# Building an adjacency matrix from one-hot products: slices of 8 destinations instead of 16, and one operation for the keys of two units

## What was changed

A unit of work is still 16 destinations, but it is two halves of 8, each with two slots of 128 edges and a key of 25 x 8 = 200 columns. TensorE does four products of 200 columns for a unit, two accumulated in each half of a bank. VectorE makes the keys of two units (1600 elements) by one TENSOR_TENSOR instead of six TENSOR_SCALARs, and the rows of two units are 1024 elements instead of 768. The eviction reads and writes the same 400 elements in another order. The slice tables of the preparation are for 392 slices instead of 196, and the block counts are summed and evicted in two rounds.

```diff
-SW = 16
+SW = 8
+HALVES = 2
+UW = HALVES * SW
...
-KEY = 512
+KCOLS = NT * SW
+KEY = 256
...
-SLOTS = 3
-TURN_SLOTS = GROUP * SLOTS
+SLOTS = 2
+US = HALVES * SLOTS
+TURN_SLOTS = GROUP * US
...
# VectorE, hots(g)
-                if g >= DEEP:
-                    dve.wait_ge(sem("slice_full"), g - DEEP + (1 if b % 2 else 2))
+                if b % 2 == 0 and g >= DEEP:
+                    dve.wait_ge(sem("slice_full"), g - DEEP + 2)
...
-                for s in range(SLOTS):
-                    k = (b % DEEP) * SLOTS + s
-                    last = v.tensor_scalar(hot_key[k][:], iota_key[:], slot_key[:, g, s:s + 1], None, ALU.is_equal)
-                last.then_inc(sem("hots_full"), 1)
+                    v.tensor_tensor(hot_key[:, b % DEEP:b % DEEP + 2].rearrange("p d s (r two) -> p (d s) r two", two=2),
+                                    iota_key[:].rearrange("p (a r two) -> p a r two", a=1, two=2).broadcast_to([P, 2 * US, KCOLS // 2, 2]),
+                                    turn_key[:, b * US:(b + 2) * US, :].rearrange("p n (a two) -> p n a two", a=1)
+                                    .broadcast_to([P, 2 * US, KCOLS // 2, 2]), ALU.is_equal).then_inc(sem("hots_full"), 2)
# ScalarE, evict(g)
-                a.activation(staged(g // 2)[:, :, (b % 2) * SW:(b % 2 + 1) * SW], bank[2 + (g + i) % RING][:, 0:NT * SW].rearrange("p (q c) -> p q c", c=SW),
+                a.activation(staged(g // 2)[:, :, (b % 2) * UW:(b % 2 + 1) * UW].rearrange("p q (h c) -> p q h c", c=SW),
+                             bank[2 + (g + i) % RING][:, 0:HALVES * KCOLS].rearrange("p (h q c) -> p q h c", h=HALVES, c=SW),
                              ACT.Copy, saturate=False, accum_out=over[:, g:g + 1]).then_inc(sem("stage_full"), 1)
# TensorE, slice_sums(g)
-                for s in range(SLOTS):
-                    k = (b % DEEP) * SLOTS + s
-                    last = mm(bank[2 + (g + i) % RING][:, 0:NT * SW], hot_row[b // 2 % 2][:, b % 2, s, :], hot_key[k][:], start=s == 0, stop=s == SLOTS - 1)
+                for k in range(US):
+                    h = k // SLOTS
+                    last = mm(bank[2 + (g + i) % RING][:, h * KCOLS:(h + 1) * KCOLS], hot_row[b // 2 % 2][:, b % 2, k, :], hot_key[:, b % DEEP, k, :],
+                              start=k == 0, stop=True, skip_group_check=True)
# TensorE, preparation
+            block_sums(0)
...
             pe.wait_ge(sem("counted"), 2)
+            block_sums(1)
+            pe.wait_ge(sem("counted"), 4)
```

More of the change, by code:

```diff
@@ L41 @@
 DEEP = 4
-NSL = (NSL + GROUP - 1) // GROUP * GROUP
-TURNS = NSL // GROUP
+NSL = (NSL + HALVES * GROUP - 1) // (HALVES * GROUP) * (HALVES * GROUP)
+NU = NSL // HALVES
+TURNS = NU // GROUP
 ACOLS = NSL * SW
-KEY = 512
+KCOLS = NT * SW
+KEY = 256
 KEY_MID = NSL // 2 * KEY
@@ L60 @@
 RELU_AT = (14, 16, 17, 19, 20, 22, 23, 25, 26)
-TURN_COLS = GROUP * SW
+TURN_COLS = GROUP * UW
 FUSED_COL = [w * TURN_COLS for w in range(NW)]
@@ L191, in gnn_ffn @@
         xb = allocator(exact_scope)
-        exact_sum = xb("exact_sum", [P, NT * SW], F32)
-        exact_part = [xb(f"exact_part{i}", [P, NT * SW], F16) for i in range(2)]
+        exact_sum = xb("exact_sum", [P, KCOLS], F32)
+        exact_part = [xb(f"exact_part{i}", [P, KCOLS], F16) for i in range(2)]
         diag = xb("diag", [P, 2, CG, P], F32)
@@ L198, in gnn_ffn @@
         first_of = xb("first_of", [P, CG * P], F32)
[L199 to L202, removed]
+        bound_row = xb("bound_row", [1, 2 * SL_T * P], I32)
+        bound = xb("bound", [P, SL_T, 2], I32)
+        slice_id = xb("slice_id", [P, SL_T], F32)
+        bnd = xb("bnd", [P, SL_T, 2], F32)
         exact_end = used[0]
@@ L213, in gnn_ffn @@
         yb = allocator(early_scope)
-        early_stage = [yb(f"early_stage{p}", [P, NT, 2 * SW], F8) for p in range(AHEAD // 2)]
-        skip_to(yb, "to_gate_z", at_messages + 5 * DT * 1024)
+        early_stage = [yb(f"early_stage{p}", [P, NT, 2 * UW], F8) for p in range(AHEAD // 2)]
+        skip_to(yb, "to_gate_a", at_messages + 4 * DT * 1024)
         counted = yb("counted", [1, 2, 2, NSL], F32)
-        gap = yb("gap", [1, 2 * NSL], F32)
         early_end = used[0]
@@ L237, in gnn_ffn @@
         deg_key = bb("deg_key", [P, NSL * SLOTS, 2], F16)
-        deg_keyi = bb("deg_keyi", [P, NSL * SLOTS], I32)
-        deg_hot = bb("deg_hot", [P, GROUP, SLOTS, SW], F16)
-        iota_key = bb("iota_key", [P, NT * SW], F16)
+        turn_key = bb("turn_key", [P, TURN_SLOTS, 2], F16)
+        gap = bb("gap", [1, 2 * NSL], F32)
+        deg_hot = bb("deg_hot", [P, HALVES * GROUP, SLOTS, SW], F16)
+        iota_key = bb("iota_key", [P, KCOLS], F16)
         iota_row = bb("iota_row", [P, P], F16)
         slice_off = bb("slice_off", [P, NSL], F32)
[L243 to L246, removed]
+        hot_key = bb("hot_key", [P, DEEP, US, KCOLS], F16)
+        deg_keyi = hot_key[:, DEEP - 2:DEEP].rearrange("p d s k -> p (d s k)").bitcast(I32)[:, 0:NSL * SLOTS]
+        hot_row = [bb(f"hot_row{s}", [P, 2, US, P], F16) for s in range(2)]
+        stage = [bb(f"stage{i}", [P, NT, 2 * UW], F8) for i in range(2)]
+        over = bb("over", [P, NU], F32)
         fill_rows = bb("fill_rows", [P, TT, ROW], F32)
@@ L357, in gnn_ffn @@
         x_kept = [nc.dram_tensor(f"x_kept{i}", (P, DT * NPAD), F16, kind="Internal").ap() for i in range(2)]
-        bound_dram = nc.dram_tensor("bound_scratch", (2 * P, 2), I32, kind="Internal").ap()
+        bound_dram = nc.dram_tensor("bound_scratch", (SL_T * P, 2), I32, kind="Internal").ap()
         inputs = sem("inputs")
@@ L542, in _ @@
             pool.memset(more[:], 0.0).then_inc(sem("more_clear"), 1)
-            pool.iota(iota_key[:], [[1, NT * SW]], base=0, channel_multiplier=0, allow_small_or_imprecise_dtypes=True).then_inc(sem("iotas"), 1)
+            pool.iota(iota_key[:], [[1, KCOLS]], base=0, channel_multiplier=0, allow_small_or_imprecise_dtypes=True).then_inc(sem("iotas"), 1)
             pool.iota(iota_row[:], [[1, P]], base=0, channel_multiplier=0, allow_small_or_imprecise_dtypes=True).then_inc(sem("iotas"), 1)
@@ L549, in _ @@
                 pool.tensor_tensor(rstd[:, t0:t1], rstd[:, t0:t1], expo[:, t0:t1], ALU.pow).then_inc(sem("rstd_ready"), 1)
-            for p in range(NSL // 2):
+            for p in range(NU // 2):
                 if p == 0:
@@ L554, in _ @@
                 pool.wait_ge(sem("stage_full"), 2 * p + 2)
-                pool.tensor_copy(adj[:].bitcast(U32)[:, :, p * (2 * SW // 4):(p + 1) * (2 * SW // 4)], staged(p)[:].bitcast(U32)).then_inc(sem("stage_free"), 1)
+                pool.tensor_copy(adj[:].bitcast(U32)[:, :, p * (2 * UW // 4):(p + 1) * (2 * UW // 4)], staged(p)[:].bitcast(U32)).then_inc(sem("stage_free"), 1)
             slow = read_slow_flag(pool)
@@ L559, in _ @@
                 pool.iota(block_id[:], [[1, CG * P]], base=0, channel_multiplier=0, allow_small_or_imprecise_dtypes=True).then_inc(sem("block_ids"), 1)
-                pool.iota(slice_id[:], [[P, 2]], base=0, channel_multiplier=1, allow_small_or_imprecise_dtypes=True).then_inc(sem("block_ids"), 1)
+                pool.iota(slice_id[:], [[P, SL_T]], base=0, channel_multiplier=1, allow_small_or_imprecise_dtypes=True).then_inc(sem("block_ids"), 1)
                 with pool.Fori(0, NSL) as sl:
@@ L746, in _ @@
             link(last)
-            link(v.tensor_copy(deg_keyi[:], slot_key[:].rearrange("p n s -> p (n s)")))
-            link(v.tensor_scalar(deg_keyi[:], deg_keyi[:], ~(KEY - SW), None, ALU.bitwise_and))
-            v.tensor_scalar(deg_key[:], deg_keyi[:].rearrange("p (n a) -> p n a", a=1).broadcast_to([P, NSL * SLOTS, 2]), float(KEY), -1.0, ALU.min, ALU.max).then_inc(sem("slot_tables"), 1)
+            link(v.tensor_copy(deg_keyi, slot_key[:].rearrange("p n s -> p (n s)")))
+            link(v.tensor_scalar(deg_keyi, deg_keyi, ~(KEY - SW), None, ALU.bitwise_and))
+            v.tensor_scalar(deg_key[:], deg_keyi.rearrange("p (n a) -> p n a", a=1).broadcast_to([P, NSL * SLOTS, 2]), float(KEY), -1.0, ALU.min, ALU.max).then_inc(sem("slot_tables"), 1)
             def state_part(u):
@@ L862, in sorted_check @@
                 counts, places = counted[:, 0], counted[:, 1]
-                dve.wait_ge(sem("counted"), 2)
+                dve.wait_ge(sem("counted"), 4)
                 link(v.scalar_tensor_tensor(gap[:], counts.rearrange("a i n -> a (i n)"), -1.0, counts.rearrange("a i n -> a (i n)"), ALU.add, ALU.mult))
@@ L875, in hots @@
                         dve.wait_ge(sem("hots_full"), g)
-                    v.tensor_copy(turn_row[:], slot_row[:, g:g + GROUP, :].rearrange("p n (s a) -> p (n s) a", a=1).broadcast_to([P, TURN_SLOTS, 2])).then_inc(sem("turn_row"), 1)
-                    dve.wait_ge(sem("turn_row"), i + 1)
-                if g >= DEEP:
-                    dve.wait_ge(sem("slice_full"), g - DEEP + (1 if b % 2 else 2))
+                    h0, h1 = HALVES * g, HALVES * (g + GROUP)
```

(56 more changed lines are left out.)

## What the kernel has to compute

```python
# x: 3125 x 256; src, dst: 53125 edges, sorted by dst
for _ in range(6):
    h = maximum(node_feats @ W1.T + b1, 0) @ W2.T + b2
    msg = segment_sum(h[src], dst, num_segments=3125)
    gx = msg @ W_ih.T + b_ih
    gh = node_feats @ W_hh.T + b_hh
    xr, xz, xn = split(gx, 3); hr, hz, hn = split(gh, 3)
    r, z = sigmoid(xr + hr), sigmoid(xz + hz)
    n = tanh(xn + r * hn)
    node_feats = (1 - z) * n + z * node_feats
# then x + node_feats, a layer norm and a top-2 mixture of 8 experts
```

## Baseline

| what | us |
|---|---|
| median of three runs | 1927.36 |
| span of the profiled execution | 1926.6 |
| PE / DVE / ACT / POOL busy over the span | 1813.1 / 1082.1 / 622.2 / 331.6 |
| 0 to 100 us: PE / DVE / ACT busy, granted clock | 60.10 / 80.28 / 41.51, 0.86 |
| 200 to 250 us: PE / DVE / ACT busy, granted clock | 48.93 / 43.39 / 23.08, 1.00 |
| 450 to 500 us: PE / DVE / ACT busy, granted clock | 50.00 / 16.87 / 12.68, 1.00 |

### One profiled run, no edit

One profiled execution on the slowest core, in us unless ns is written; L12 is line 12 of the kernel. 1 busy time (PEld: TensorE's weight loads), 2 busy tenths in 40 slices (PEclk: granted clock), 3 DMA queues, 4 the chain that ended last, 5 costly groups with the idle time before them and its releaser, 6 DMA issues.

```text
span 1926.6 us, 30095 instructions
## 1 busy us (share of the span) xinstructions
PE 1813.1 (94%) x10713; PEld 1089.6 (57%) x10714; DVE 1082.1 (56%) x2575; ACT 622.2 (32%) x1285; POOL 331.6 (17%) x443
## 2 busy tenths in 40 slices
PE   4799999999999999999999999999999999839996
PEld 3554555556445664456644566445674556539996
DVE  7888888854445643445434454334553466636775
ACT  2544444434121241222411224121241112216664
POOL 2011111101555400000000000000000032234565
PEclk8899999999999999999999999999999999959999
DMA  8950000002343300000000000000000011654543
GB/s 257 335 181 1 2 1 2 2 1 87 128 142 130 108 2 1 1 1 1 2 1 1 1 1 2 1 1 1 1 1 1 12 54 46 250 225 76 88 74 55
DMA packets 74245, 109.61 MB, mean 57 GB/s; under 512 B 12077, under 2 KB 65112, under 8 KB 72818
## 3 DMA queue, kind: packets, MB, share of 16 engines
q1 hardware_dynamic: 49724, 49.17, 8.1%
q0 software_dynamic: 18368, 38.09, 8.0%
q10 hardware_dynamic: 6006, 20.40, 2.7%
HBM read 43.59 MB, written 65.05 MB: 56 GB/s over the span
## 4 chain that ended last, share of the span: by engine, by line
PE 72%; issue 14%; POOL 7%; DVE 4%; ACT 1%; DMA 1%; POOLq 0%; ACTq 0%; DVEq 0%
PE bank L1663 36%; PE bank L1687 25%; PE bank L1638 5%; PE bank L1713 5%; POOL out L643 3%; POOL slot_in L620 2%; POOL tick L642 1%; DMA out<-slot_y,dest 1%; ACT stage L1365 1%; DVE hot_key L894 1%; DVE st L701 0%; POOL rstd L612 0%; DMA e_dst<-in_dst 0%; DVE hot_row L888 0%; DVE x_lo L754 0%
## 5 line engine op out<-in xcount | busy, mean ns | idle before, releaser
L1663 PE MATMUL bank<-adj,r_hi 128*128 128x512 fp8e4 (+4 forms) x2100 | 730.1, 352 | 0.0
L1663 PE MATMUL bank<-adj,r_lo 128*128 128x512 fp8e4 (+4 forms) x2016 | 702.2, 352 | 0.0
L1663 PEld LDWEIGHTS bank<-adj,r_hi 128*128 128x128 f16 x2100 | 205.6, 98 | 188.0 <-issue 0.8
L1663 PEld LDWEIGHTS bank<-adj,r_lo 128*128 128x128 f16 x2016 | 197.3, 98 | 179.3 <-issue 0.8
L781 DVE SCALAR_TENSOR_TENSOR m_lo<-bank,msg_unit,m_hi 128x512 f16<-128x512 f32 (+4 forms) x84 | 57.2, 682 | 284.7 <-ACT m_hi L1295 280.4
L1687 PE MATMUL bank<-x_hi,wht_hi 128*128 128x512 f16 (+4 forms) x504 | 177.3, 352 | 0.5 <-DVE m_lo L781 0.5
L1687 PE MATMUL bank<-m_hi,wct_hi 128*128 128x512 f16 (+4 forms) x504 | 177.3, 352 | 0.0
L1687 PE MATMUL bank<-m_hi,wct_lo 128*128 128x512 f16 (+4 forms) x504 | 177.3, 352 | 0.0
L1687 PE MATMUL bank<-m_lo,wct_hi 128*128 128x512 f16 (+4 forms) x504 | 177.3, 352 | 0.0
L1687 PE MATMUL bank<-x_hi,wht_lo 128*128 128x512 f16 (+4 forms) x504 | 177.3, 352 | 0.0
L1687 PE MATMUL bank<-x_lo,wht_hi 128*128 128x512 f16 (+4 forms) x504 | 177.3, 352 | 0.0
(11 more groups left out here) (309 smaller groups left out, 2804.5 us busy)
## 6 DMA issues: line engine op xcount, KB each, us to landing
slot_in<-fill_rows SPq DMA_DIRECT2D x2, 13520.0 KB, 65.2
ffn_scratch<-pair POOLq DMA_DIRECT2D x32, 512.0 KB, 3.3
ffn_w<-ffn_scratch ACTq DMA_DIRECT2D x8, 2048.0 KB, 15.9
x_rows<-in_L_ffn_W POOLq DMA_DIRECT2D x32, 256.0 KB, 3.9
slot_x<-slot_in SPq DMA_DIRECT2D x30, 260.0 KB, 3.1
xa<-in_x ACTq DMA_DIRECT2D x2, 1536.0 KB, 12.3
x<-in_x SPq DMA_DIRECT2D x1, 3072.0 KB
out<-x SPq DMA_DIRECT2D x4, 512.0 KB
```

The source lines that it names most:

```text
L1663: last = mm(bank[f][:, 0:n], r[:, q, f * P:(f + 1) * P], c, start=q == 0 and i == 0, stop=q == NT - 1 and i == len(todo) - 1)
```

## Expected

TensorE was taken to bound the fused stretch; 16 to 25 us gained in units, less 1 to 4 us lost in preparation, was summed to about 20 us less: 1908 us, range 1898 to 1921.

## On the chip

The edit saved 1.1% of the run time.

The kernel takes 1904.66 us, median of four runs (1903.63 to 1910.68), against 1927.4 us before; the ratio is 0.9887, with a 95% interval of 0.9869 to 0.9906. It is faster by 22.7 us. The profiled execution has a span of 1903.1 us against 1926.6 us.

A forecast was written before the change was run, and what follows sets the result against it.

The forecast's parts named there:

- What sets the time: Fused stretch: TensorE, busy 48.9 of 50 us, sets the pace; about 150 units gain, 16 to 25 us in all.
- The cost of a short product: TensorE's 200-column products: cost goes with columns, 0.083 to 0.098 us each, so a unit takes 0.11 to 0.17 us less.
- The units that gain nothing: Each turn of 28 units: some five wait for ScalarE's eviction without other TensorE work and gain nothing.
- VectorE's merged operation: VectorE, pair of units: 0.99 us for keys plus 0.70 us for rows, 1.68 us together instead of 2.17 us.
- The way to a slower kernel that was named: Merged key operation about 1.7 us, short products about 0.15 us: unit 0.6 us, kernel near 1948 us; slower: chance 0.05.
- The preparation: Before most units: longer "above" passes and slot tables add perhaps 4 us on VectorE's chain; net 1 to 4 us lost.
- the early pairs of units: Early pairs of units: expected to give back 2 us of the preparation's growth on VectorE's chain.
- The second round of block sums: In the preparation: the added second round was expected to hide behind VectorE.

## Looking back

### Why the prediction was right, and where a step of it missed

Forecast were 1908 us (1898 to 1921); measured were 1904.66 us, against 1927.4 us before. The sum itself was rounded loosely: its terms, 16 to 25 us gained in the units and 1 to 4 us lost in the preparation, leave 12 to 24 us with a middle of 18 us, not the 20 us that were taken.

**What sets the time.** The prediction said that TensorE's columns set the pace of the build, and that VectorE must only stay out of the way. That is the main cause of the outcome: a unit of 16 destinations takes TensorE 0.35 us instead of 0.51 us, and a turn of 28 units 44.43 instead of 48.53 us. Two more short products in each unit, which bring TensorE's columns back to 1200 and leave the rest of the change, bring the turn back to 48.72 us and the kernel to 1935.31 us. The merged key operation put into the kernel before leaves the turn at 48.53 us and makes the kernel slower, 1934.0 us.

**The cost of a short product.** It was put at 0.083 to 0.098 us, by columns, from a row of 256-column products at 0.109 us each. By columns alone that row gives 0.085 us; no row was named for the upper end. (The unit's 0.51 us less four of these is 0.12 to 0.18 us, not the 0.11 to 0.17 us that were stated.) Four take 0.35 us and eight 0.69 us, 0.086 us each, and the weight load that each needs stays hidden. So a unit gains about 0.16 us, near the upper end of what was stated. The Trainium skill's page "TensorE: Matmul & The Clock Gate", section "Back-to-back issue gap", gives columns divided by 2.4, plus 2.5 ns, as the gap of an isolated matmul at the higher clock, and about 81 ns for 128 columns and 131 ns for 512 in a stream of weight loads and matmuls. An estimate worked out from that page is 86 ns for 200 columns by the first and 90 ns by a straight line between the other two. The trace agrees with the first, and more plainly at 448 columns: twelve products with a weight load each take 2.27 us, 189 ns each, where the first gives 189 ns and the line 123 ns. The measurement decides.

**The units that gain nothing.** Five units a turn, which wait for ScalarE's eviction, were left out of the sum. The trace has the term in another form: all 28 units and the shorter degree sum save TensorE 4.69 us of busy time a turn, and 0.59 us come back as idle time, in waits for the eviction. Five units of 0.16 us would have been 0.8 us. A turn so gains 4.1 us, where 23 units at 0.11 to 0.17 us are 2.5 to 3.9 us: the gain of the later turns was sized low.

**VectorE's merged operation.** The estimate was 0.99 us for 1600 key elements and 0.70 us for 1024 row elements; the rows have 1.02 and 0.69 us. VectorE's busy share of a turn falls from 41.96 of 48.53 us to 36.75 of 44.43 us. The care was needed: with the short products and eight separate key operations VectorE was busy 44.45 us in a turn of 47.80 us, TensorE waited for keys, and the kernel took 1931.73 us, slower than before. So the two parts of the change work only together. The way to a slower kernel that was named, 1.7 us for the merged operation and 0.15 us for a short product, did not come about: they take 1.02 and 0.086 us.

**The preparation.** A net loss of 1 to 4 us was forecast, and it is 2.6 us, but that is luck in part: its two terms were both too large, and the errors cancel. The longer tables cost VectorE 2.8 us, not 4 (from the first edge operation to the last slot table 26.81 us before, 29.61 after). Of this the cheaper keys of the early pairs of units gave back nothing, not 2: from the first edge operation to the build's first unit after the preparation it is 2.8 us more too (77.28 us before, 80.10 after). This unit starts only 2.59 us later, as the edges came 0.23 us earlier. Why the early pairs gave nothing back stays open. The second round of block sums did hide: from the first edge operation to 51.4 us the chain that ended last stays on VectorE.

**The step that missed.** The prediction counted the doubled tables in the preparation only. The check that the edges are sorted reads tables of the same length, and it stands between two key operations at the start of the third turn, where no other TensorE work covers it. Twice the slices made its five operations last from 149.31 to 153.46 us instead of from 153.76 to 156.28 us. TensorE waited 3.71 us there; before, two waits of 0.95 and 0.50 us. Then its granted clock was 0.50, the 1.2 GHz level, from 155.2 to 158.4 us, and twelve gate products took 3.53 instead of 2.27 us. So the turn up to there gained 2.10 us where each later turn gains 4.1. With the check moved to the message part of the second turn the kernel took 1901.15 us, 3.5 us less. That is what the whole check costs at this place against the other one, not its 1.6 us of growth alone: with the merged operation put into the kernel before, where the check has its old length, TensorE waited 2.20 us there and then ran at a granted clock of 0.50 from 164.5 to 167.3 us. The keys made for two units at once have a part in the wait, then; how the loss divides between them and the longer check was not measured.

The low sizing of the turns and this unforeseen loss point opposite ways. That the sum came out within 3.3 us of the measurement is in part luck.

### What to carry to other kernels

Where one engine sets the pace, price a change by that engine's time for one unit of work, read from start to start in a busy row, and then ask of each other engine whether its work still fits into the shorter turn: here the smaller products were worth 4.1 us a turn only because the one-hot keys got cheaper at the same time. When an index gets finer, look for every operation whose length grows with it, also those far from the preparation, and above all where they stand: a check that takes VectorE 4.15 us, 1.6 us more than before, cost the changed kernel 3.5 us at a place with no cover, against a place beside the messages.

### What the runs showed of the hardware that was not expected

GpSimd's copies take longer beside a merged operation. The copies into `adj` of the build, 128 x 200 elements of 32 bits, have these durations (min/median/max in ns, first and last start in us), after the change,

```profile
L561 POOL COPY adj<-stage x66: 355/971/1155, 160.6 to 368.1; 128x200 uint32<-128x200 uint32 x66
```

with the merged operation put into the kernel before, where the key operation is longer (1.42 us),

```profile
L556 POOL COPY adj<-stage x61: 356/1257/1515, 158.6 to 367.5; 128x200 uint32<-128x200 uint32 x61
```

and with the short products and eight TENSOR_SCALARs for the keys:

```profile
L561 POOL COPY adj<-stage x61: 356/419/848, 160.7 to 368.6; 128x200 uint32<-128x200 uint32 x61
```

In the kernel before, the median is 354 ns and the longest copy 1064 ns. The median goes with the mean length of the longest TENSOR_TENSOR that VectorE runs for each pair of units: 354 ns at 0.57 us, 419 at 0.72, 971 at 1.02 and 1257 at 1.42 us; the maxima do not keep this order. In the changed kernel a copy that started at 234.85 us, 0.05 us behind a key operation, took 1.15 us, and one that started at 229.83 us, when a key operation was all but over, 0.38 us. The Trainium skill's page "SBUF — State Buffer", section "Who interferes with whom", says that a `tensor_tensor` with both inputs in SBUF contends with GpSimd's reads; the medians agree. GpSimd was busy only 12.48 of 44.43 us, but in the changed kernel one of its copies stands on the chain that ended last at the end of each of four turns, between two evictions; in the kernel before the chain goes through none in the build. One of the four:

```profile
240.86 0.60 ACT stage L1378 x2
241.46 0.05 issue
241.52 0.65 POOL adj L561
242.17 0.04 issue
242.21 0.59 ACT stage L1378 x2
```

Beside the 0.35 us of an undisturbed copy that is an estimated 0.3 us a turn, half of the 0.59 us of idle time that TensorE gained; no run tested it. With the merged operation put into the kernel before, the turn kept its 48.53 us, though the copies of a turn took 14.09 us instead of 6.85 us.

TensorE's granted clock fell to half after waits that a small change made longer. In the changed kernel one wait of 3.71 us was followed by 3.2 us at a granted clock of 0.50. With the short products and eight key operations, waits of 1.75 and 1.21 us with two units between them were followed by 2.7 us at 0.50, and so at the start of each of the last four turns. In the kernel before, waits of 0.95 and 0.50 us at the third turn's start were followed by products at 1.00. A wait of TensorE of the longer kind is dearer than its own length: in the changed kernel the twelve gate products behind it took 1.26 us more.
